# A decoder layer on one core: a norm's scaling moved to VectorE, other copies, splits and first units reordered, and the first text loaded in two transfers

### What is the reference?

```python
x = x + _L0_attn_ref(_layernorm(x), Wq, Wkv, Wo, bo)   # every score within 112 tokens is masked alike: a mean of the values
x = x + _L0_xattn_ref(_layernorm(x), ctx_2048, ...)
x = x + _L0_ffn_ref(_layernorm(x), Wg, Wu, Wd, Wr, temperature)

# in _L0_xattn_ref: 257 image keys and 118 text keys per batch, 16 heads of 32
q = rms_norm(linear(x, q_w, q_b), norm_q_w)
k = rms_norm(linear(ctx_txt, k_w, k_b), norm_k_w);  v = linear(ctx_txt, v_w, v_b)
k_img = rms_norm(linear(ctx_img, k_img_w, k_img_b), norm_k_img_w);  v_img = linear(ctx_img, v_img_w, v_img_b)
return linear(attention(q, k_img, v_img) + attention(q, k, v), o_w, o_b)

# in _L0_ffn_ref: every expert for every token, weighted by a router
h = silu(x @ Wg[e]) * (x @ Wu[e])
out = sum over e of weights[:, e] * (h @ Wd[e])
```

### What was edited?

The second layer norm's scaling of a tile of tokens (`x2_norm`) is done by VectorE in one pass (subtract the mean, multiply by the root) instead of by ScalarE with a bias that VectorE prepared. In the last six attention steps the dense unit `t2` is issued ahead of the third turn, as in the other steps. ScalarE's exponentials ahead of a values' copy are two heads instead of one; Wo's four splits stand in one step, n = 22, instead of two in 22 and two in 23; GpSimd adds the bias of one tile in step 19 instead of 11, so that the tiles behind it shift. The first text tile comes in two transfers, each with a semaphore of its own. In the first stage, the units between which the small products of the self attention stand move by one; the sums of the squared keys come after the third value tile; VectorE takes the first context remainder earlier and the mean over the keys after Wq's remainders.

```diff
 UNITS = [("kt", t, c) for t in range(2) for c in range(C)]
-UNITS += [(u, 0) for u in ("k0", "k1", "k2", "k3", "v0", "v1", "s", "v2")] + [("vl",)]
+UNITS += [(u, 0) for u in ("k0", "k1", "k2", "k3", "v0", "v1", "v2", "s")] + [("vl",)]
 UNITS += [(f"k{c}", 1) for c in range(C)] + [("q", 0, c) for c in range(C)]
...
 
-BIAS_STEPS = (2, 6, 10, 11, 14, 15, 18)
+BIAS_STEPS = (2, 6, 10, 14, 15, 18, 19)
 
...
             sp.dma_start(wk_raw[:, :, 0:H2], wkT[:, :, 0:H2]).then_inc(d_wk[0], 16)
-            sp.dma_start(txt_raw[0][:], ctx_txt[0]).then_inc(d_txt[0], 16)
+            for j in range(2):
+                k = slice(2 * j, 2 * j + 2)
+                sp.dma_start(txt_raw[0][:, k, :], ctx_txt[0, :, k, :]).then_inc(d_txt[j], 16)
             sp.dma_start(wk_raw[:, :, H2:D], wkT[:, :, H2:D]).then_inc(d_wk[1], 16)
             sp.dma_start(col[:], cols).then_inc(d_small, 16)
-            sp.dma_start(txt_raw[1][:], ctx_txt[1]).then_inc(d_txt[1], 16)
+            sp.dma_start(txt_raw[1][:], ctx_txt[1]).then_inc(d_txt[2], 16)
             sp.dma_start(X[:], x.rearrange("(t p) d -> p t d", p=P)).then_inc(d_x, 16)
...
             ktxt(1, 1)
+            ktxt(1, 2)
             pe.wait_ge(ln0_done, 1)
...
             mm.then_inc(sums_mm, 1)
-            ktxt(1, 2)
+            ktxt(1, 3)
             pe.wait_ge(mean_done, 1)
...
             mm.then_inc(turned_mean_mm, 1)
-            ktxt(1, 3)
+            keys(0, 0)
             pe.wait_ge(turned_mean_done, 1)
...
             mm.then_inc(mean_v_mm, 1)
-            keys(0, 0)
+            keys(0, 1)
             pe.wait_ge(mean_v_done, 1)
...
             mm.then_inc(heads_mm, 1)
-            keys(0, 1)
+            keys(0, 2)
             pe.wait_ge(heads_done, 1)
...
             mm.then_inc(attn_mm, 1)
-            keys(0, 2)
             keys(0, 3)
+            values(0, 0)
             pe.wait_ge(o4_lo_done, 1)
...
                 broadcast(b)
-            values(0, 0)
+            values(0, 1)
             for j in range(4, NT):
                 broadcast(j)
-            values(0, 1)
+            values(0, 2)
             square_sums(0)
-            values(0, 2)
             last_values()
...
                     first_product(0, 0, 0, False)
-                if n >= 4 * (B - 2) + 2:
-
-                    turn(n, 2)
-                    dense(STEPS[n][0])
-                else:
-                    dense(STEPS[n][0])
-                    turn(n, 2)
+                dense(STEPS[n][0])
+                turn(n, 2)
                 dense(STEPS[n][1])
...
             wk_split(0)
-            act.wait_ge(d_txt[0], 16)
             for k in range(C):
+                act.wait_ge(d_txt[k // 2], 16)
                 hi(txt_hi[0][:, k, :], txt_raw[0][:, k, :]).then_inc(txt_hi_done, 1)
             wk_split(1)
-            act.wait_ge(d_txt[1], 16)
+            act.wait_ge(d_txt[2], 16)
             hi(txt_hi[1][:], txt_raw[1][:]).then_inc(txt_hi_done, 1)
...
             ktxt_out(0, 2)
+            ktxt_out(0, 3)
             act.wait_ge(d_wki, 16)
             hi(wki_hi[:], wki_raw[:]).then_inc(wki_hi_done, 1)
-            ktxt_out(0, 3)
             act.wait_ge(ln0_var, 1)
...
             ktxt_out(1, 0)
+            ktxt_out(1, 1)
             act.wait_ge(d_wvi, 16)
             hi(wvi_hi[:], wvi_raw[:]).then_inc(wvi_hi_done, 1)
-            ktxt_out(1, 1)
             act.wait_ge(d_wv, 16)
...
 
-            def x2_norm(b):
-                act.wait_ge(ln2_done, b + 1)
-                if b >= 2:
-                    act.wait_ge(fill_mm, AT["t2", b - 2] + 1)
-                act.activation(xn2[b % 2][:], X[:, b, :], ACT.Identity, bias=nmr[:, b:b + 1],
-                               scale=rstd[:, b:b + 1]).then_inc(xn2_done, 1)
-
             def xt_out(b):
...
                     xt_out(m - 2)
-                if m == NT - 1:
-                    x2_norm(m - 1)
                 first = STEPS[n][0] if m < 2 else None
+
+                heads = 1 if first and first[0][0] == "k" else 2
                 if n + 2 < N:
-                    exps(n + 2, 0, 1)
+                    exps(n + 2, 0, heads)
                 dense_out(first)
                 if n + 2 < N:
-                    exps(n + 2, 1, 2)
-                if n + 2 < N:
-                    exps(n + 2, 2, 3 if m >= 1 else 4)
+                    exps(n + 2, heads, 3 if m >= 1 else 4)
                 if m == 6:
...
                 dense_out(STEPS[n][1])
-                if 1 <= m < NT - 1:
-                    x2_norm(m - 1)
                 if g == 1 and b + 3 < B:
...
                 if n == N - 10:
-                    wo_split(0)
-                    wo_split(1)
+                    for c in range(C):
+                        wo_split(c)
                 elif n == N - 9:
                     split_o(0)
-                    wo_split(2)
-                    wo_split(3)
                 elif n == N - 7:
...
             x2_root(NT - 1)
-            x2_norm(NT - 1)
             silus(0, 0, 0)
...
             dve.tensor_scalar(means[:], ps[:, 0, :], mcorr[:, 0:1], 1.0 / S, ALU.subtract, ALU.mult).then_inc(mean_done, 1)
-
+            ctx_rest(0)
             dve.wait_ge(d_small, 16)
...
             dve.wait_ge(dve_own, own.next())
-            ctx_rest(0)
             dve.wait_ge(turned_mean_mm, 1)
...
             ctx_rest(1)
-            key_mean(0)
             ln1_sums(1)
...
                 lo(wq_lo[i][:], wq_raw[i][:], wq_hi[i][:]).then_inc(wq_lo_done, 1)
+            key_mean(0)
             xt1_rest(0)
...
 
-            def x2_rstd(b):
+            def x2_norm(b):
                 s = slice(b, b + 1)
...
                 dve.wait_ge(dve_own, own.next())
-                dve.scalar_tensor_tensor(nmr[:, s], mv[:, b, 0:1], -1.0, rstd[:, s], ALU.mult, ALU.mult).then_inc(ln2_done, 1)
+
+                if b >= 2:
+                    dve.wait_ge(fill_mm, AT["t2", b - 2] + 1)
+                dve.tensor_scalar(xn2[b % 2][:], X[:, b, :], mv[:, b, 0:1], rstd[:, s], ALU.subtract, ALU.mult).then_inc(xn2_done, 1)
 
...
                     if m == NT - 1:
-                        x2_rstd(m - 1)
+                        x2_norm(m - 1)
                     turned(n)
...
                         if m == 1:
-                            x2_rstd(0)
+                            x2_norm(0)
                         key_norm(b + 1, 1)
...
                 if 2 <= m < NT - 1:
-                    x2_rstd(m - 1)
+                    x2_norm(m - 1)
                 if g == 2 and b + 3 < B:
...
             x2_sums(NT - 1)
-            x2_rstd(NT - 1)
+            x2_norm(NT - 1)
             product(0, 0, 0)
...
```

More of the change, by code:

```diff
@@ L147, in decoder @@
         nmax, psums, prec = (at(n, 4544 + 128 * i, [S, G, R, 2]) for i, n in enumerate(("nmax", "psums", "prec")))
-        nmr = at("nmr", 4928, [P, NT])
         tril = at("tril", 5056, [P, E, E])
@@ L263, in decoder @@
         d_wk = [sem(f"d_wk{j}") for j in range(2)]
-        d_txt = [sem(f"d_txt{t}") for t in range(2)]
+        d_txt = [sem(f"d_txt{t}") for t in range(3)]
         d_ctx = [sem(f"d_ctx{i}") for i in range(2)]
@@ L297, in decoder @@
                              "pt2_done"))
-        wo_hi_done, wo_lo_done, ot_hi_done, ot_lo_done, ln2_var, ln2_root, ln2_done, xn2_done = (
-            sem(n) for n in ("wo_hi_done", "wo_lo_done", "ot_hi_done", "ot_lo_done", "ln2_var", "ln2_root",
-                             "ln2_done", "xn2_done"))
+        wo_hi_done, wo_lo_done, ot_hi_done, ot_lo_done, ln2_var, ln2_root, xn2_done = (
+            sem(n) for n in ("wo_hi_done", "wo_lo_done", "ot_hi_done", "ot_lo_done", "ln2_var", "ln2_root", "xn2_done"))
         xt_hi_done, wr_zero, wr_hi_done, wr_lo_done, router_act, router_dve = (
```

### Where does the old version spend its time?

The page is one execution under the profiler, slowest core; times in us unless marked ns, Lnnn a source line. Parts: engine busy times, 40 slices in busy tenths (PEclk is TensorE's granted clock), DMA queues, the critical chain, the costliest instruction groups (busy, mean ns, idle before and its releaser), DMA issues.

```text
span 762.4 us, 12382 instructions
## 1 busy us (share of the span) xinstructions
PE 740.3 (97%) x4605; PEld 625.1 (82%) x4605; DVE 497.7 (65%) x837; ACT 382.4 (50%) x955; POOL 495.8 (65%) x407
## 2 busy tenths in 40 slices
PE   5999999999999998999999999999999999999998
PEld 4879787777777766889899898898898898898986
DVE  5578666779787798758646548449358367466473
ACT  4633678788787789645244333234133333334220
POOL 2854258788887676629397948947758668659500
PEclk9999999999999999999999999999999999999999
DMA  8621011011010111250012031021111111120102
GB/s 338 257 74 43 1 42 43 2 43 43 2 44 1 58 56 57 74 189 1 1 72 94 1 111 55 24 88 55 56 56 56 55 56 57 56 80 30 56 1 96
DMA packets 21434, 48.12 MB, mean 63 GB/s; under 512 B 1920, under 2 KB 3456, under 8 KB 20864
## 3 DMA queue, kind: packets, MB, share of 16 engines
q1 hardware_dynamic: 21376, 47.34, 17.6%
HBM read 43.65 MB, written 1.84 MB: 60 GB/s over the span
## 4 chain that ended last, share of the span: by engine, by line
PE 80%; DVE 10%; POOL 5%; issue 3%; ACT 2%; DMA 1%; SPq 0%; DVEq 0%; ACTq 0%; POOLq 0%
PE ps L318 24%; PE ps L319 23%; PE ps L320 23%; PE ps L635 3%; POOL prob L1846 3%; PE ps L618 2%; DVE tmp L1618 2%; DVE blk L1623 2%; PE ps L651 2%; DVE h_lo L1234 1%; DVE nmax L1418 1%; DVE u L1618 1%; DMA txt_raw<-in_ctx_txt 1%; ACT prob L993 1%; POOL ksq L1779 1%
## 5 line engine op out<-in xcount | busy, mean ns | idle before, releaser
L1846 POOL TENSOR_TENSOR prob<-prob,prec 112x1028 f32<-112x1028 f32 x64 | 91.7, 1455 | 35.6 <-DVE prec L1423 34.8
L993 ACT ACTIVATE prob<-ps,nmax 112x257 f32<-112x257 f32 (+1 forms) x256 | 103.2, 426 | 15.2 <-DVE nmax L1418 15.2
L1948 POOL TENSOR_TENSOR w_res<-w_raw,w_hi 128x512 fp32r<-128x512 f32 x56 | 89.8, 1614 | 29.6 <-ACT w_hi L852 29.0
L1634 DVE SCALAR_TENSOR_TENSOR acc<-ps,wtok,acc 128x512 f32<-128x512 f32 x56 | 41.7, 748 | 72.8 <-PE ps L320 72.7
L318 PE MATMUL ps<-ed_hi,h_hi 128*128 128x512 f32 x224 | 88.0, 393 | 1.1 <-DVE h_lo L1234 0.9
L319 PE MATMUL ps<-ed_lo,h_hi 128*128 128x512 f32 x224 | 87.3, 390 | 0.0
L320 PE MATMUL ps<-ed_hi,h_lo 128*128 128x512 f32 x224 | 87.3, 390 | 0.0
L319 PE MATMUL ps<-t_lo,w_hi 128*128 128x448 f32 x224 | 82.0, 366 | 0.0
L318 PE MATMUL ps<-t_hi,w_hi 128*128 128x448 f32 x224 | 81.9, 365 | 0.0
L1857 POOL TENSOR_TENSOR ed_lo<-ed_raw,ed_hi 128x512 fp32r<-128x512 f32 x32 | 41.2, 1317 | 53.7 <-ACT ed_hi L852 53.7
L1418 DVE TENSOR_REDUCE nmax<-ps 112x1 f32<-112x257 f32 (+1 forms) x192 | 65.2, 409 | 11.6 <-PE ps L618 11.4
(11 more groups left out here) (287 smaller groups left out, 2027.7 us busy)
## 6 DMA issues: line engine op xcount, KB each, us to landing
ed_raw<-in_wd SPq DMA_DIRECT2D x8, 1024.0 KB, 5.5
w_raw<-in_wg SPq DMA_DIRECT2D x7, 1024.0 KB, 5.5
w_raw<-in_wu SPq DMA_DIRECT2D x7, 1024.0 KB, 5.6
ctx_raw<-in_ctxT SPq DMA_DIRECT2D x8, 768.0 KB, 4.6
txt_raw<-in_ctx_txt SPq DMA_DIRECT2D x2, 944.0 KB, 6.6
X<-in_x SPq DMA_DIRECT2D x1, 1792.0 KB, 11.9
acc<-X SPq DMA_DIRECT2D x7, 256.0 KB, 4.7
out<-acc SPq DMA_DIRECT2D x7, 256.0 KB, 2.0
```

What stands on the lines that cost most here:

```text
L993: act.activation(prob[g][:, r, k0:k1], ps[0:S, r, k0:k1], ACT.Exp, bias=nmax[:, g, r, kind:kind + 1], accum_out=psums[:, g, r, kind:kind + ...
L1634: dve.scalar_tensor_tensor(acc[:, j, :], ps[:, down_bank(e, j), :], wtok[:, j, e:e + 1], acc[:, j, :], ALU.mult, ALU.add).then_inc(acc_don ...
L1846: pool.tensor_tensor(p, p, prec[:, g, :, kind:kind + 1].to_broadcast([S, R, k1 - k0]), ALU.mult)\
L1948: pool.tensor_tensor(results[u][i], sources[u][i], f(w_hi[u][i][:]), ALU.subtract).then_inc(w_lo_done[u], 1)
```

### What were the times without the change?

| | |
|---|---|
| median of 3 runs | 764.56 us (763.76 to 764.69) |
| profiled execution: its own time | 764.23 us |
| profiled execution: span | 762.4 us |
| busy: TensorE | 740.3 us (97%) |
| busy: VectorE | 497.7 us (65%) |
| busy: GpSimd | 495.8 us (65%) |
| busy: ScalarE | 382.4 us (50%) |
| chain that ended last | PE 80%, DVE 10%, POOL 5%, issue 3%, ACT 2%, DMA 1% |

### What was predicted before the run?

The prediction took TensorE, 97% busy, to bound the kernel, so only its waits could be won: 0.5 + 0.3 + 2.4 = 3.2 us off 764.56 gave 761.4 us, range 758.8 to 764.7.

### Faster or slower?

The kernel now needs 0.99% more time.

The changed kernel took 772.97 us, the median of four runs (768.10 to 774.33), against 764.42 us before: a ratio of 1.0099, 95% interval 1.0069 to 1.0129. It is slower by about 8.5 us. The profiled execution took 771.82 us.

A forecast was written before the change was run, and what follows sets the result against it.

The forecast's parts named there:

- TensorE bounds the kernel, so only its waits can be won: Wherever the change acts: TensorE is 97% busy, so only its waits, 8.6 us of them ahead of the first product, can shrink.
- The start: Ahead of the first text remainder: half the text landing earlier lets ScalarE fill VectorE's 0.63 us gap; about 0.5 us won.
- The first units: First stage, sums and mean over keys moved: the 0.7 us wait for the mean may shrink; 0.3 us won.
- The last attention steps: Last eight steps: scaling off ScalarE, transposes ahead of the turn, Wo's splits earlier; 2.4 of 4.0 us of waits won.
- The rival, VectorE falling behind by its passes: Attention steps: five 0.64 us passes delay scores by 3.2 us; late bank read adds about 1.7; 766.3 us; chance of slower 0.11.
- The bias and the values' copy: GpSimd's bias and ScalarE's values' copy: they move work between engines with slack; nothing won.

### Why was the prediction wrong?

The prediction was 761.4 us, 3.2 us faster than before; the kernel took 772.97 us, 8.5 us slower. The main cause of the slowdown is two pauses of TensorE that the change made, in the first stage and in attention step 30, each with a spell at half the clock behind it. With the first stage's order put back and two passes of GpSimd started 1.2 us later, the kernel took 759.82 us at a full clock; below, this is the kernel with both causes undone. An attention step is counted from the start of its values' products.

- **TensorE bounds the kernel, so only its waits can be won: half of the truth.** Its waits can also be added to. In the profiled execution of the kernel before, the granted clock was 1.00 in every stretch of 20 us up to the last; in the changed one it fell to 0.50, 1.2 GHz, after TensorE had been idle for 1.46 and 2.25 us within 7 us, and again after 2.74 us. The clock withheld at most 1.7 and 5.1 us in the profiled execution, 6.8 us beside a span that grew by 7.7 us; the three waits themselves sum to 6.4 us, and the change's gains elsewhere stand against them. The runs agree: the one with a mean clock of 0.997 took 768.10 us, those with 0.989 took 774.12 and 774.33 us. The prediction had no term for it.
- **The start, 0.5 us from two transfers of the first text: right, a little small.** The first product started at 7.86 us instead of 8.64.
- **The first units, a gain of 0.3 us: wrong, and this is the first step that failed.** From the first product to the first scores the changed kernel lost 5.8 us. The pass that reads the bank of the key sums (the mean over the keys) was put behind Wq's remainders, 2.35 us of VectorE, while the second unit behind the sums needs the bank: a wait of 2.25 us in place of 0.7. The broadcasts of the attention sums came a unit later, 46.2 instead of 43.3 us, so ScalarE stood 5.5 us for the norm's sums that VectorE makes of them, and copied the next values late: a wait of 1.46 us. The prediction saw that VectorE reads later and yet counted a shorter wait; its rival charged 1.7 us for it. With the mean alone put back in its old place the kernel won 3.9 us (766.03 to 762.14 us, both with GpSimd's passes held back).
- **The last attention steps, 2.4 us won of the waits for ScalarE: the size came out near by luck, and a consequence was missed, the second step that failed.** The 4.0 us of waits are gone, but in the kernel with both causes undone 3.9 us of others stand there, 2.8 of them for VectorE's own work, and steps 24 to 31, in which nearly all of the 4.0 us had stood, got only 0.6 us shorter. Steps 22 and 23 got 1.6 us shorter, which brings the sum near the forecast. The norm has no part in these 1.6 us: moved alone in the kernel before, it left the two steps at 15.9 us; taken back out of the changed kernel, it left them at 14.3. That Wo's splits made them is argued from VectorE's idle 2.0 us ahead of Wo's remainders, which went, and was not run alone. Nor did taking the scaling off ScalarE win anything: with it back on ScalarE and the rest of the change kept, steps 24 to 31 took 45.0 us, against 46.1 with it on VectorE and 46.7 before. What was missed is what the freed ScalarE sets off: without its norm pass it split the last part of the first up weights early enough for GpSimd to make its four remainders in a row, where GpSimd had stood 2.08 us between the two pairs before, and VectorE's tiny root operation, 0.16 us in the step before, lasted 3.67 us until the last of them ended. The copy behind it came late and TensorE stood 2.74 us. With those GpSimd passes held back and nothing else changed the operation took 1.22 us, the pause 0.29 us, and the kernel 6.9 us less. The norm's move alone, made in the kernel before, brought the four passes in a row and cost 1.2 us in the median (765.58 us against 764.37); taking that move alone back out of the changed kernel removed the pause (765.40 us).
- **The rival, VectorE falling behind by its passes, 766.3 us: the right engine, and a part of the reason.** The norm's pass took 0.55 us, less than the 0.64 us charged, and its five passes did not cost 3.2 us. They were not free either: steps 24 to 31 are 1.1 us longer with the norm on VectorE, even with GpSimd held back. The loss in step 30 was another: there VectorE was held by GpSimd, not full.
- **The bias and the values' copy, nothing: wrong by 1.2 us in the good sense.** Steps 0 to 21 got that much shorter, in the profiles of the changed kernel and of the one with both causes undone alike; which of the two edits did it was not separated.

In the Trainium skill, the page "SBUF — State Buffer", section "Who interferes with whom", states that VectorE and GpSimd share a port pair under an exclusive lock, and that a VectorE instruction with two SBUF inputs contends with a GpSimd instruction that reads SBUF. The traces agree: the root's operations that were held have two SBUF inputs, and the longest hold ends within 0.04 us of the end of a GpSimd pass (318.85 against 318.83 us). That page of the Trainium skill says in its section "Terms" that the lock is "held for the full instruction"; by this trace one VectorE operation stood through three GpSimd instructions in a row (3.67 us, passes of 1.28 us each), so the cost is not bounded by one of them.

What stays open: how long the clock stays low after a pause. Behind the same hold of 3.67 us and the same wait of 2.74 us it withheld 5.1 us in one profile and 1.7 us in another, in which the first pause was absent, and the mean clock differs between executions of one kernel as well (0.995 to 1.000 with the first stage's order put back); no run here tells why. A kernel with both the first stage's order and the norm's scaling put back was not run. Also open is why GpSimd sometimes lets VectorE in after one pass (1.20 us) and sometimes only after three.

### What carries over to other kernels?

Freeing an engine moves the work that waited behind it: list what it starts earlier, and look whether that falls on a VectorE operation on TensorE's path while GpSimd works through a row of passes. In a kernel where TensorE is 97% busy at full clock, price a new pause of a few microseconds with what the lower clock behind it takes as well, and look at the granted clock first when a small reordering costs more than its waits. When a reader of a shared bank is moved, count the unit that needs the bank next, not the engine that reads it.

### What did the runs show of the hardware that was not expected?

- A VectorE operation on one number per partition took 0.16 us alone and 3.67 us beside a row of GpSimd passes of 1.28 us; with a gap in the row it took 1.2 us.
- Behind pauses of 2.25 and 2.74 us of TensorE the granted clock was 0.50, 1.2 GHz, for 3 to 10 us; in two other profiles it stayed at 1.00 behind a pause of 1.46 us (only the mean over the keys put back, and GpSimd's passes held back) and one of 1.45 us (the norm's move alone).
